# Moving threshold tiles between GpSimd and ScalarE in the first and the last graph of a graph-attention kernel

**Profile.** How to read it: one execution, slowest core, us unless ns; L and a number is a source line. 1 busy time by engine, 2 the same in 40 slices (tenths; PEclk the granted TensorE clock), 3 DMA queues, 4 the chain that set the end, 5 groups by cost and what they waited for, 6 DMA issues and landing times.

```text
span 502.5 us, 15984 instructions
## 1 busy us (share of the span) xinstructions
PE 419.1 (83%) x6730; PEld 410.6 (82%) x6730; DVE 448.4 (89%) x701; ACT 430.6 (86%) x497; POOL 408.0 (81%) x234
## 2 busy tenths in 40 slices
PE   7938989989979889788988999889979999598730
PEld 7828979988979789788987989879979999598730
DVE  4286889889899999999999999999899979997895
ACT  2399699899879998999989998999979998999402
POOL 3169999999999599978999599989999896869601
PEclk9778989979999999999999799989988899799965
DMA  7490767508802774137802773137702062110021
GB/s 136 52 376 7 83 254 148 106 6 95 344 25 85 73 255 141 52 56 95 326 28 85 75 261 132 44 57 103 308 1 85 3 254 87 47 41 1 1 85 42
DMA packets 14900, 56.02 MB, mean 111 GB/s; under 512 B 1648, under 2 KB 2544, under 8 KB 10736
## 3 DMA queue, kind: packets, MB, share of 16 engines
q1 hardware_dynamic: 12656, 46.62, 24.7%
q0 software_dynamic: 2176, 8.39, 17.1%
HBM read 75.71 MB, written 4.46 MB: 160 GB/s over the span
## 4 chain that ended last, share of the span: by engine, by line
DVE 35%; PE 18%; issue 18%; ACT 17%; POOL 10%; DVEq 1%; ACTq 0%; POOLq 0%
ACT g L638 16%; DVE g L766 10%; PE acc L539 7%; POOL g L396 6%; DVE sumg L770 6%; PE mps L560 4%; DVE xp L875 3%; POOL rs L380 2%; PE acc L448 2%; DVE stats L919 2%; DVE fps L942 2%; PE fps L526 2%; DVE agg L912 2%; DVE xp L867 1%; POOL xn L411 1%
## 5 line engine op out<-in xcount | busy, mean ns | idle before, releaser
L638 ACT ACTIVATE g<-s1bc,bigs 128x1024 fp8e4<-128x1024 f32 x346 | 364.7, 1143 | 0.0
L396 POOL TENSOR_SCALAR g<-s1bc,bigs 128x1024 uint8<-128x1024 f32 x158 | 330.7, 2093 | 32.8 <-DMA s1bc<-s_rows 13.4
L539 PE MATMUL acc<-xp,g 128*128 128x102 bf16 x4096 | 212.8, 214 | 26.9 <-DVE g L766 15.7
L539 PEld LDWEIGHTS acc<-xp,g 128*128 128x128 fp8e4 x4096 | 206.9, 99 | 29.4 <-issue 28.3
L766 DVE TENSOR_TENSOR g<-g,mask 128x2048 uint32<-128x2048 uint32 x64 | 150.8, 2357 | 23.0 <-POOL g L396 18.6
L560 PE MATMUL mps<-xp,mask 128*128 128x136 bf16 x1536 | 118.6, 237 | 1.9 <-ACT mask L654 1.9
L560 PEld LDWEIGHTS mps<-xp,mask 128*128 128x128 fp8e4 x1536 | 113.4, 99 | 2.2 <-issue 2.2
L380 POOL TENSOR_TENSOR rs<-var,minus_half 128x8 f32<-128x8 f32 x16 | 40.0, 2502 | 46.2 <-DVE var L932 35.1
L770 DVE TENSOR_REDUCE sumg<-acc 128x272 f32<-128x816 f32 x64 | 63.8, 997 | 0.2
L484 PE MATMUL fps<-ident,xn 128*128 128x128 f32 x96 | 21.8, 313 | 10.9 <-DVE x_res L949 10.9
L484 PEld LDWEIGHTS fps<-ident,xn 128*128 128x128 f32 x96 | 17.2, 224 | 11.5 <-issue 11.5
(11 more groups left out here) (80 smaller groups left out, 363.3 us busy)
## 6 DMA issues: line engine op xcount, KB each, us to landing
s1bc<-s_rows SPq DMA_DIRECT2D x32, 1024.0 KB, 6.4
adj<-in_adj_dram POOLq DMA_DIRECT2D x8, 1024.0 KB, 13.8
x_res<-in_x_dram SPq DMA_DIRECT2D x9, 512.0 KB, 3.7
x_ln<-in_x_dram SPq DMA_DIRECT2D x7, 512.0 KB, 6.6
out_dram<-x_res SPq DMA_DIRECT2D x7, 512.0 KB, 2.8
out_dram<-x_res SPq DMA_DIRECT2D x2, 256.0 KB, 2.0
s_rows<-sT SPq DMA_DIRECT2D x8, 32.0 KB, 4.9
w_sb<-in_L_gnn_W_dram SPq DMA_DIRECT2D x1, 64.0 KB, 3.5
```

Of the source, the lines that this page charges most:

```text
L396: pool.tensor_scalar(gu8[:, h % NG, j, :], s1bc[:, h, :], BIG, bigs2[p][:, j, h:h + 1], ALU.mult, ALU.add).then_inc(gen_pool, 1)
L539: last = nc.tensor.matmul(acc[h % 2][:, t, 0:CP].rearrange("p (a c) -> p a c", a=PARTS), g8[:, h % NG, j, t * P:(t + 1) * P], xp16[p][:, j ...
L638: nc.scalar.activation(g8[:, h % NG, j, :], s1, ACT.Relu, bias=bigs2[p][:, j, h:h + 1], scale=BIG, saturate=False).then_inc(gen_act, 1)
```

**Starting point.**

- median of 3 runs: 501.29 us (501.2 to 501.7)
- profiled execution, its own time: 504.45 us
- span of the profiled execution: 502.5 us
- VectorE busy: 448.4 us (89%)
- ScalarE busy: 430.6 us (86%)
- TensorE busy (matmul): 419.1 us (83%)
- GpSimd busy: 408.0 us (81%)
- line 638, ScalarE's tiles: 346 at 1143 ns
- line 396, GpSimd's tiles: 158 at 2093 ns

**Reference program.**

```python
h = relu(layernorm(x))                       # x: (8, 1024, 128)
Wh = (h @ W).reshape(B, N, H, HEAD_DIM)      # H = 8, HEAD_DIM = 16
s1 = einsum('bnhd,d->bnh', Wh, a1)
s2 = einsum('bnhd,d->bnh', Wh, a2)
e = s1[:, :, None, :] + s2[:, None, :, :] + edge_emb[edge_types]
e = where(e > 0, e, 0.2 * e)
e = where((adj == 0)[..., None], -1e9, e)
alpha = softmax(e, axis=2)
h = einsum('bijh,bjhd->bihd', alpha, Wh).reshape(B, N, F)
out = x + elu(layernorm(h) * gamma + beta)
```

**Change tried.** The two tables of GpSimd's tiles for the first and the last graph get other numbers. In graph 0 GpSimd makes 2 tiles instead of 3 in heads 0 and 1, and 3 instead of 2 in heads 3 and 5; its total there stays 21. In the last graph it makes 2 instead of 3 in heads 4 and 5; its total falls from 23 to 21. ScalarE makes one more or one fewer in the same heads, as its share is what the others leave.

```diff
     FIRST = [0, 0, 1, 1, 1, 0, 0, 0]
     MID = [0] * H
     LAST = [0] * H
-    POOL_FIRST = [3, 3] + [3, 2] * (H // 2 - 1)
+    POOL_FIRST = [2, 2] + [3] * (H - 3) + [2]
     POOL_MID = [3, 2, 3, 2, 3, 2, 2, 2]
-    POOL_LAST = [3, 2] + [3] * (H - 2)
+    POOL_LAST = [3, 2, 3, 3, 2, 2, 3, 3]
```

**Estimate beforehand.** Both ends of the run were taken to be bound by GpSimd's tiles. Head 5's tile in the last graph (1.2 us) and the opening's idle time (0.3 us) gave 1.5 us less: 499.8 us, between 498.4 and 501.3 us.

**Effect.** The kernel needs nearly the same time, 0.39% less.

| | before | after |
|---|---|---|
| median of 14 runs each | 502.03 us (501.17 to 505.23) | 500.75 us (497.84 to 501.57) |
| ratio after to before | | 0.9961, 95% interval 0.9946 to 0.9976 |
| profiled execution, its own time | 504.45 us | 500.85 us |
| span of the profiled execution | 502.5 us | 498.9 us |
| line 396, GpSimd's tiles | 158, 330.7 us | 156, 325.8 us |

The ratio says 1.96 us less (0.0039 x 502.03 us), with an interval of 1.2 to 2.7 us.

A forecast was written before the change was run, and what follows sets the result against it.

The forecast's parts named there:

- The end and the sign: Whole kernel: 1.5 us less, 499.8 us; faster by over 0.2% with chance 0.6, within 0.2% 0.32, slower 0.08.
- Head 5's tile: Last graph: head 5's third GpSimd tile lies on the path; masks of heads 5 and 6 move 1.2 us earlier.
- Head 4's tile: Last graph: removing it frees GpSimd only ahead of a wait for VectorE's variance, so it is worth nothing.
- The opening: Graph 0: first masks one to two GpSimd tiles earlier, the lead given back except the idle time, about 0.3 us.
- ScalarE as a limit: Last graph: two added tiles use up 1.03 us of idle; head 6 ready at 465.5 us, just ahead of GpSimd's 466.2 us.
- The way in which the time could have ended slower: Graph 0: ScalarE's extra tiles cause a 1 to 2 us delay kept through the middle graphs, cancelling the gain: 502.3 us.
- The size of the sum: Whole kernel: 1.2 us from the last graph plus 0.3 us from the opening, 1.5 us less.

**Why the prediction was right, and which step of it missed.**

**The end and the sign: right.** I forecast 499.8 us, 1.5 us less than the 501.29 us then known. Measured were 1.96 us less (ratio 0.9961, interval 0.9946 to 0.9976). The time itself, 500.75 us, is 0.95 us above the forecast, because the kernel before took 502.03 us in the same comparison.

**The main cause** is the last graph. With its table alone changed, the stretch from VectorE's first mask of that graph (line 766) to the last variance (line 932) took 58.05 us instead of 59.70 us; in the changed kernel it is 58.04 us, and in the two other traces with the old table 59.73 and 59.78 us. So some 1.65 us of the gain are made there.

**Head 5's tile, forecast 1.2 us: right.** VectorE sat idle for this head until GpSimd's third tile was done. With one tile fewer in head 5 alone, the idle time fell from 2.52 to 1.30 us and the stretch shrank by 1.13 us. Head 6's mask still waits 1.82 us for GpSimd, so it moved with head 5's, and VectorE works with hardly a gap from there to the last variance.

**Head 4's tile, forecast as worth nothing: wrong.** The step that failed: I reasoned that GpSimd, once done with head 4, only waits for VectorE's variance, so its time there was free. But the tile also holds up VectorE. Its third tile was still running when VectorE began its normalising product (line 912), two operands from SBUF, and the product took 1.77 to 1.78 us in every trace with that tile and 1.22 to 1.23 us in both without it. That lies on the path to the variance GpSimd waits for. Taking head 4's tile as well as head 5's shortened the stretch by a further 0.52 us.

The Trainium skill, page "SBUF — State Buffer", section "Who interferes with whom", says that a VectorE instruction with two SBUF inputs contends with a GpSimd instruction that reads SBUF. The Trainium skill's section "SBUF: two separate sides" on that page adds that the one that starts first holds the shared ports for its whole length, and the other fully blocks. By that rule the product should have started its real work when the tile ended, and the trace agrees in kind and nearly in size: the tile ended 0.70 us after the product's start, and the product was 0.56 us longer. Here the tile had started 0.42 us ahead of the product. Where two starts lie closer, their order in the trace doesn't tell which of the two is held: in the changed kernel a tile that started at 60.56 us, 0.11 us ahead of a mask, took 3.31 us instead of 1.12 us, and the mask its usual 2.29 us.

**The opening, forecast as a lead given back but for 0.3 us: right.** Heads 0 to 2 were masked 1.2 to 2.4 us earlier, heads 3 to 5 1.2 us, head 6 only 0.4 us. With the opening's table alone changed, the time from GpSimd's first tile to graph 0's variance fell by about 0.15 us, and in the changed kernel by 0.4 us. With heads 0 and 1 lightened but heads 3 and 5 left at two tiles it fell by 2.3 us, so the two tiles put back are what cancels the lead. That kernel, with the last graph's old table, took 0.9956 of the time before (0.9925 to 0.9986), a saving like that of the whole change; its opening together with the new last table was not tried. GpSimd works there with hardly a gap, so within graph 0 moving tiles between heads changes only when VectorE waits.

**ScalarE as a limit: right that it didn't bind in the last graph.** In the last graph its two added tiles filled its 1.03 us of idle time, and the masks of heads 5 and 6 were still released by GpSimd, head 6's only just: ScalarE's last tile of head 6 ended at 463.36 us and GpSimd's at 463.68 us, 0.3 us apart where 0.7 us were forecast. In graph 0 ScalarE did bind in the trace with the opening's table alone changed: its tiles of head 1 ended at 39.87 us, 0.8 us behind GpSimd's, and VectorE waited for them. The way in which the time could have ended slower, ScalarE's delay in graph 0 carried through the middle graphs, didn't come about: graph 0's variance came no later, as head 6 waits for GpSimd anyway.

**The size of the sum.** Forecast were 1.2 + 0.3 us; the runs show 1.1 + 0.5 us in the last graph and 0.15 to 0.4 us in the opening, 1.8 to 2.1 us together. The half us that was missed is head 4's.

**What to carry to other kernels.**

Where an engine is busy without a gap, moving its work between items of one stretch only moves the waits; to gain, take work off it, or take it off the last item that somebody waits for. Before calling a tile free because its engine idles after it, look at what runs beside it on the other engine: an instruction there that is longer than one of the same size without a neighbour may have been held up. Compare across lines too: here all seven full products of line 912 were long in the kernel before (1.77 to 1.85 us), and it is VectorE's other product of 128x1024 values (line 942) that took 1.22 us. With a start that varies by several us, compare stretches between marks of the trace, counted from the same event, and not ends.

**What the runs showed of the hardware that was not expected.**

GpSimd's first tile started between 25.18 and 29.41 us in the six traces, when the score rows had landed, though nothing ahead of it differs between the kernels. In the three traces with starts at 25.18, 25.49 and 26.45 us TensorE's granted clock in the stretch from 11.5 to 17 us was 0.99 of full speed; in the three with starts at 27.78, 29.29 and 29.41 us it was 0.74, 0.84 and 0.74. Slice by slice, it fell from full speed (2.4 GHz) to half (1.2 GHz) between 16 and 17 us in the first three and between 14 and 16 us in the others. Before that TensorE had been at work, then idle for 1.2 us, and then at the sixteen score products of line 504, which took 1.96 us in the first three and 3.36, 2.46 and 3.45 us in the others. That accounts for 0.5 to 1.5 us of the 4 us. ScalarE wrote out the scores (line 649) between 18.13 and 20.84 us, and from there to GpSimd's first tile it took 6.87 to 9.47 us, which moved as much; why was not tried. A later start was partly made up: from GpSimd's first tile to graph 0's variance the old table took 82.05 us from 25.49 us but 81.28 us from 29.29 us.
